# Scratch by halves of the stack, and negated maxima sent from GpSimd's queue

## The edit

The scratch has the half of the stack as its outermost dimension, so a half's rows of all slots lie together; each store is made in two, one for each half of the partitions; each load reads 48 contiguous rows. The two transfers of the negated maxima per step are issued by GpSimd, after the same waits, and `plan` places them in GpSimd's order.

```diff
-             ("d", ISSUE_US * 2, back))
+             ("g", ISSUE_US * 2, back))
...
-            step(("p_store", l, c, w), ("d", ISSUE_US * 3, [("g", ("p_split", l, c, w, 3))]))
+            step(("p_store", l, c, w), ("d", ISSUE_US * 6, [("g", ("p_split", l, c, w, 3))]))
...
-        SCR = {(l, c, w): nc.dram_tensor(f"scratch_parts{l}{c}{w}", [SLOTS, P, made(l, c, w)[1] * P], BF16).ap()
+        SCR = {(l, c, w): nc.dram_tensor(f"scratch_parts{l}{c}{w}", [2, SLOTS, HROWS, made(l, c, w)[1] * P], BF16).ap()
...
-        STORED = 16 * 2 * 3
+        STORED = 16 * 2 * 2 * 3
...
+                    elif s[0] == "turn":
+
+                        _, l, u, g = s
+                        i, (a0, na, _, _, part) = NTH_UNIT[l, u, g], UNITS[l][u]
+                        pool_waits.wait_ge("v_ring", sm, nth["v", s])
+                        if part == 1:
+                            pool_waits.wait_ge("t_scores", sm, latest("t", last_scores(l, u - 1, g)))
+                        rows = len(max_rows(l, u)) * NC_ROWS
+                        for e in range(2):
+                            at = HROWS * e + EXTRA + MAX_ROWS[max_rows(l, u)[0]]
+                            pool.dma_start(QS[at:at + rows, 2 * g:2 * g + 2, a0 * P:(a0 + na) * P],
+                                         CTS[e:4 * rows:2, i % 2, 0:na * P]).then_inc(sm[f"d_max{i % 2}"], 16)
...
                         for part, times in ((0, 3), (1, 2), (2, 1)):
-                            parts = PARTS[:, w, 0:times, 0:n]
-                            if w == 0:
-                                parts = PARTS[:, w, part, 0:n].unsqueeze(1).to_broadcast([P, times, n])
-                            sp.dma_start(SCR[l, c, w][at:at + times].rearrange("s p t -> p s t"), parts)\
-                                .then_inc(sm[f"d_scratch{l}{c}"], 16)
+                            for e in range(2):
+                                half = slice(HROWS * e, HROWS * (e + 1))
+                                parts = PARTS[half, w, 0:times, 0:n]
+                                if w == 0:
+                                    parts = PARTS[half, w, part, 0:n].unsqueeze(1).to_broadcast([HROWS, times, n])
+                                sp.dma_start(SCR[l, c, w][e, at:at + times].rearrange("s p t -> p s t"), parts)\
+                                    .then_inc(sm[f"d_scratch{l}{c}"], 16)
                             at += times
...
                                 sp.dma_start(to[at:at + EXTRA],
-                                             SCR[l, c, w].rearrange("s (e d m) t -> e s d m t", e=2, d=HD)[e]).then_inc(done, 16)
-                    elif s[0] == "turn":
...
+                                             SCR[l, c, w][e].rearrange("s (d m) t -> (s d) m t", d=HD)).then_inc(done, 16)
```

More of the change, by code:

```diff
@@ L340, in all_steps @@
             if part == 1:
-                ps.append(("d", ("turn", l, u - 1, g)))
+                ps.append(("g", ("turn", l, u - 1, g)))
             tail = is_ffn(l) and hi == (position(l, a) // 2 + 1) * 2 * P
@@ L349, in all_steps @@
         step(("turn", l, u, g), ("t", 0.06 * na, [("g", split)]),
-             ("v", 0.07 + 0.07 * na, [("d", ("turn",) + two)] if two else []),
-             ("d", ISSUE_US * 2, back))
+             ("v", 0.07 + 0.07 * na, [("g", ("turn",) + two)] if two else []),
+             ("g", ISSUE_US * 2, back))
         for kt, lo, n in pieces(l, u):
@@ L355, in all_steps @@
             for s in score_steps(l, u, g, kt):
-                step(s, ("t", 0.015 + s[6] * max(w, 64) / 2400, [("d", ("turn", l, u, g)), score_chain]),
+                step(s, ("t", 0.015 + s[6] * max(w, 64) / 2400, [("g", ("turn", l, u, g)), score_chain]),
                      ("s", 0.06 + s[6] * w / 1180, [("t", ("values",) + old)] if old else []))
@@ L466, in all_steps, with moves_turned @@
     return steps
+def moves_turned(op):
+    return op[0] == "g" and op[1][0] == "turn"
 def plan():
@@ L490, in length @@
     def length(op):
-        return ops[op][0] + (DMA_US if op[0] == "d" else SIGNAL)
+        return ops[op][0] + (DMA_US if op[0] == "d" or moves_turned(op) else SIGNAL)
     left = {op: len(us) for op, us in users.items()}
@@ L513, in plan @@
             for later in inside[name][1:]:
-                if later != "d":
+                if later != "d" and not moves_turned((later, name)):
                     needed[op] |= {d for d in ops[(later, name)][1] if d[1] != name}
@@ L554, in plan @@
         e, name = op
-        if name in bank and e == [k for k in inside[name] if k != "d"][-1]:
+        if name in bank and e == [k for k in inside[name] if k != "d" and not moves_turned((k, name))][-1]:
             banks.append(bank[name])
@@ L680, in macaron_kernel @@
             for s in order[e]:
+                if moves_turned((e, s)):
+                    continue
                 name = SIGNALS.get((e, s[0]), OTHERS.get(e))
```

## The program it belongs to

```python
def _L0_ffn_ref(x, ...):
    h = _rms(x, n1_w)
    q = _rms(heads(wq), qn_w); k = _rms(heads(wk), kn_w); v = heads(wv)
    scores = jnp.einsum('bhqd,bhkd->bhqk', q, k) * HD ** (-0.5)
    scores = jnp.where(causal[None, None], scores, -jnp.inf)
    attn = jax.nn.softmax(scores, axis=-1)
    ao = jnp.einsum('bhqk,bhkd->bhqd', attn, v)... @ wo.T
    x = x + ao                       # first 32 features of ao set to 0
    xf = _rms(x, n2_w)
    moe = wts[:, 0:1] * o0 + wts[:, 1:2] * o1 + wts[:, 2:3] * o2 + wts[:, 3:4] * o3
    return x + moe
x = x + 0.5 * _L0_ffn_ref(_layernorm(x), ...)
x = x + _L0_attn_ref(_layernorm(x), Wq, Wk, Wv, Wo)    # + slopes * rel, softmax, Wo
x = x + 0.5 * _L0_ffn_ref(_layernorm(x), ...)
```

## Where the time went without the edit

| | us |
|---|---|
| time, median of 3 runs | 670.05 (666.7 to 671.7) |
| the profiled execution's own time | 670.52 |
| its span on the slowest core | 668.7 |
| PE busy | 560.9 (84%) |
| DVE busy | 460.7 (69%) |
| ACT busy | 389.1 (58%) |
| POOL busy | 141.3 (21%) |
| transfers of 22.92 MB on the hardware queue | 14.3% of 16 engines' span |
| one maximum over scores on VectorE (L1057), mean | 0.634 |

### Its profile

How to read it: one execution, slowest core, us unless ns; L and a number is a source line. 1 busy time by engine, 2 the same in 40 slices (tenths; PEclk the granted TensorE clock), 3 DMA queues, 4 the chain that set the end, 5 groups by cost and what they waited for, 6 DMA issues and landing times.

```text
span 668.7 us, 12238 instructions; the slowest of 8 cores (659.3 to 668.7 us)
## 1 busy us (share of the span) xinstructions
PE 560.9 (84%) x4616; PEld 302.8 (45%) x4616; DVE 460.7 (69%) x1124; ACT 389.1 (58%) x719; POOL 141.3 (21%) x375
## 2 busy tenths in 40 slices
PE   0759829999999993689789999999997189899865
PEld 0534414666565643344223334445553145466544
DVE  4429818988989723599769889999851197686343
ACT  0425515688496882166657777667697058458621
POOL 4424402301314302021200010012131044131010
PEclk9669959999999997699989999999999599999969
DMA  8331420000000205121300000000004411100000
GB/s 145 135 102 42 137 55 3 2 2 2 3 3 5 79 17 96 30 70 27 91 5 3 2 2 2 2 2 2 3 8 105 98 37 49 27 3 3 10 0 9
DMA packets 36548, 23.71 MB, mean 35 GB/s; under 512 B 5400, under 2 KB 35336, under 8 KB 36360
## 3 DMA queue, kind: packets, MB, share of 16 engines
q1 hardware_dynamic: 36488, 22.92, 14.3%
HBM read 13.58 MB, written 8.91 MB: 34 GB/s over the span
## 4 chain that ended last, share of the span: by engine, by line
PE 69%; DMA 11%; DVE 8%; SPq 5%; issue 3%; POOL 2%; ACT 2%; POOLq 0%; DVEq 0%
PE PS L805 18%; PE PS L785 18%; PE PS L762 15%; DMA QS<-scratch_parts 8%; PE PS L908 7%; DVE NM L1057 5%; PE PS L917 3%; PE PS L740 2%; SPq L1435 2%; DMA X<-x 1%; DMA QS<-CTS 1%; PE PS L765 1%; PE PS L848 1%; PE PS L774 1%; SPq L1417 1%
## 5 line engine op out<-in xcount | busy, mean ns | idle before, releaser
L1057 DVE TENSOR_REDUCE NM<-PS 128x1 f32<-128x512 f32 (+1 forms) x544 | 312.5, 634 | 79.5 <-PE PS L765 44.6
L936 ACT ACTIVATE EXPS<-PS 128x512 f32<-128x512 f32 x496 | 270.3, 604 | 117.2 <-PE PS L785 114.1
L762 PE MATMUL PS<-KZ,QS 128*128 128x512 bf16 (+1 forms) x544 | 181.0, 376 | 44.2 <-DMA QS<-scratch_parts 28.8
L785 PE MATMUL PS<-QS,KZ 128*128 128x256 bf16 (+2 forms) x992 | 192.7, 277 | 17.0 <-DMA QS<-CTS 15.0
L805 PE MATMUL PS<-EXPS,V 128*32 128x256 f32 (+2 forms) x1984 | 155.9, 392 | 0.7 <-ACT EXPS L936 0.7
L785 PEld LDWEIGHTS PS<-QS,KZ 128*128 128x128 bf16 x992 | 76.3, 98 | 125.4 <-DVE NM L1057 32.4
L762 PEld LDWEIGHTS PS<-KZ,QS 128*128 128x128 bf16 x544 | 53.9, 101 | 94.6 <-issue 31.8
L805 PEld LDWEIGHTS PS<-EXPS,V 128*32 128x32 f32 x1984 | 40.6, 108 | 56.0 <-issue 47.2
L908 PE MATMUL PS<-HID,W 128*128 128x256 f32 x228 | 61.5, 414 | 5.1 <-ACT HID L1021 4.9
L1333 POOL CAST CT<-NM 128x8 bf16<-128x8 f32 (+2 forms) x44 | 8.6, 194 | 244.9 <-DVE NM L1068 112.8
L1319 POOL TENSOR_SCALAR_AFFINE_SELECT EXPS<-EXPS 128x512 f32<-128x512 f32 x48 | 30.3, 635 | 106.7 <-ACT EXPS L936 99.7
(11 more groups left out here) (116 smaller groups left out, 471.4 us busy)
## 6 DMA issues: line engine op xcount, KB each, us to landing
KZ<-scratch_parts SPq DMA_DIRECT2D x16, 192.0 KB
scratch_parts<-PARTS SPq DMA_DIRECT2D x15, 192.0 KB, 2.2
QS<-scratch_parts SPq DMA_DIRECT2D x14, 192.0 KB
scratch_parts<-PARTS SPq DMA_DIRECT2D x18, 128.0 KB, 2.4
W<-weights SPq DMA_DIRECT2D x1, 2050.0 KB, 17.3
QS<-query_rows SPq DMA_DIRECT2D x6, 256.0 KB, 12.9
KZ<-scratch_parts SPq DMA_DIRECT2D x4, 384.0 KB
scratch_parts<-PARTS SPq DMA_DIRECT2D x3, 384.0 KB, 3.2
```

The source lines that it names most:

```text
L762: last = pe.matmul(to[:, 0:hi - lo], QS[:, h // 2, a * P:(a + 1) * P], KZ[:, h % 2, h // 2, lo:hi], start=True, stop=not tail)
L785: last = pe.matmul(to[:, k * n * P:(k + 1) * n * P], KZ[:, h % 2, h // 2, kt * P:(kt + 1) * P], QS[:, h // 2, lo * P:(lo + n) * P], start= ...
L936: act.activation(exps(l, u, g, kt)[:, j:j + many, :], ring_bank(s, many * n).rearrange("p (j n) -> p j n", j=many), ACT.Exp).then_inc(sm[" ...
L1057: dve.tensor_reduce(NM[:, i % 2, (lo - k0 * P) // BANK, a - a0, j:j + 1], ring_bank(s, hi - lo), AXX, ALU.max, negate=True).then_inc(sm["v ...
```

## Expected

Bound mostly by TensorE and VectorE's maxima, by transfers at layer starts and late chunks; loads 28 and queue 8 (36 us) less, stores 8 and GpSimd/order 3 more, clock 5 less: net 30 less, 640 us, range 623 to 658.

## Timing with the edit

Faster: a run takes 1.1% less time than it did.

The changed kernel took 662.87 us (median of 4 runs, 661.48 to 665.42) beside 670.88 us for the kernel before (median of 4): a ratio of 0.9889, 95% interval 0.9858 to 0.992. That is 8 us less, where 30 had been forecast. The ratios of this document are to the kernel before as it ran on the same chip. They leave out the executions in which the cores of one die showed a lower granted clock than the others and took some per cent longer, so a ratio can differ a little from that of the medians.

A forecast was written before the change was run, and what follows sets the result against it.

The forecast's parts named there:

- loads (28 less): Scratch load waits on the chain: 18 us become 8, 14.6 become 8, three others together 25 become 13; about 28 us less.
- What bounds the starts of layers and chunks: Layer starts and late query chunks: bound by transfers, query-stack loads 7.6% of the chain, about 51 us, on six engines.
- At an unchanged rate per engine, some 260 GB/s: Scratch loads of 48 rows: shared by all sixteen engines, 94/0.36 gives some 260 GB/s; transfer waits shrink to under half.
- The forecast took 10 us from the start of the second layer and 6.6 from that of the third: Load waits at layer starts: the 18 us at 255 to 273 become 8, the 14.6 us at 517 become 8.
- The gains at three late or first chunks: The other three load waits on the chain: some 25 us together become 13.
- Split stores, "1 to 2 us on the chain at each of five chunks": Chunk stores: 12 issues instead of 6, where 6 took 4.1 us; 1 to 2 us at each of five chunks, 8 us more.
- The maxima's queue, 8 us: Negated maxima at 86 us: 9.3 us to arrive behind loads; own queue and shorter loads give back about 8 us.
- The rival that GpSimd's issues (580 ns each) and waits would cost 1 us for each of 44 steps: GpSimd's transfers and in-order waits: 44 groups lose 1 us or more each, store issues eat the rest; 680 us; slower 0.08.
- "The order of all engines shifts; I put 3 us on that": GpSimd waits for VectorE's copy, issues 88 small transfers, and all engines' order shifts: 3 us more.
- The clock, 5 us back: Work after load gaps: granted clock stood at 0.50 in a gap; shorter gaps leave less work at lower clock, 5 us less.

## Review

### Why the prediction was wrong

The forecast was 640 us, 30 us less; the time fell by 8. The sum was made of loads (28 less), the maxima's queue (8 less), stores (8 more), GpSimd and the order (3 more) and the clock (5 less).

The main cause is that the loads did not become as fast as the engines that were added: with 2.5 times the share of busy engines the rate rose 1.3 times, from 95 to 125 GB/s, where some 260 had been forecast. The split stores then cost more than their 8 us. Both are measured in a kernel that has the whole change but in which every engine issues in the order of the kernel before (the old order, against the new one of the changed kernel). It took 663.12 us (0.9867), much as the changed kernel did (662.87, 0.9889), so about 20 us of the forecast were missing with no new order at all.

**What bounds the starts of layers and chunks: right.** The prediction said that PE waits there for loads and that a load runs on six engines. PE did wait there for loads, and a load of slots ran at a share near 6 of 16 (0.36). With only the scratch's slots outermost again, so that each load reads 6 slots of 8 rows, the changed kernel took 697.71 us and not 662.87, so the way a load is spread does matter. The Trainium skill, in "DMA: Bandwidth & Descriptors", section "Why a DMA increments its semaphore by 16 and not by 1", says that a transfer runs on the largest number of engines up to 16 that divides the outermost sizes of both its sides. By that rule 6 slots against 48 rows give 6 engines and 48 against 48 give 16. The shares in stretches with loads alone, 0.36 and 0.40 and then 1.02, agree.

**"At an unchanged rate per engine, some 260 GB/s": the step that failed, and the main cause.** In the wait before the second layer, with the whole change in the old order, the engines' share rose from 0.40 to 1.02 and the rate only from 95 to 125 GB/s; before the third layer, where stores were under way too, it went from 0.56 and 124 to 1.16 and 145. Per unit of share the rate halved, from 238 to 123 GB/s and from 221 to 125. The stretches before the second layer, first of the kernel before and then of the change in the old order:

```profile
256.50:269.40 12.90, 0.00 (x0) 0.00 (x0) 0.35 (x1) 0.00 (x0) 1.47 (x3) 0.54 0.40 95
```

```profile
253.20:261.10 7.90, 0.00 (x0) 0.00 (x0) 0.35 (x1) 0.00 (x0) 0.82 (x2) 0.50 1.02 125
```

The forecast took 10 us from the start of the second layer and 6.6 from that of the third; the time from SP's first issue to PE's first matmul got 4.3 and 4.0 us shorter. The gains at three late or first chunks, 2.5 to 3.1 us from the first load to PE, are near the 4 that were forecast for each. In all the loads gave some 17 us, not 28.

So something other than the number of engines sets the rate of these loads. What it is was not isolated. It is not what 16 engines can move in this kernel: on the same core of the same run, in a stretch that mostly loads the weights (2050 KB onto all 128 partitions, 16 KB to each), the same share went with 332 GB/s:

```profile
12.00:18.00 6.00, 3.56 (x10) 2.55 (x10) 4.02 (x4) 1.54 (x4) 5.85 (x6) 1.00 1.03 332
```

The scratch loads differ from that one in at least two ways: they write 48 partitions, and in runs of 512 or 1024 bytes. The Trainium skill, in "SBUF — State Buffer", section "Door 1: The DMA port swizzle", says that the rate depends on how many of 16 ports the partitions reach, and that partitions 0 to 63 reach one half of them. Each load here writes 48 partitions of one half of the stack, which would put a ceiling on it that more engines do not lift. The section's own measurement for partitions 0 to 63 is 196 GB/s, more than the 125 to 148 here, so the ports alone do not give the figure. No run here moved the same bytes to other partitions or in longer runs, so both stay arguments.

**Split stores, "1 to 2 us on the chain at each of five chunks": mis-sized where it hurts.** A store issue took 0.61 to 0.65 us of SP, and 12 of them about 7.8 us. With the order held, the first load came 9.1 to 9.4 us after the first store, where it had been 4.6 to 5.2. That is 4 to 4.5 us more at the first chunk and at the last chunks of the second and third layer, some 13 us together and more than the loads gave back there. In the new order, and with loads by slots, whole stores against split ones measured 2.0% of the time of the kernel before, 13 us. The forecast had 8.

**The maxima's queue, 8 us: right.** PE's wait for these rows in the first layer fell from 14.85 to 6.58 us with the whole change in the old order. With the negated maxima sent from SP again and all else as in the changed kernel, the time was 672.35 us (1.0021) where the changed kernel has 0.9889: the queue is worth 1.3%, 9 us. The rival that GpSimd's issues (580 ns each) and waits would cost 1 us for each of 44 steps did not come.

**"The order of all engines shifts; I put 3 us on that": a term without a row behind it, and it is no single number.** The kernel before with nothing changed but the order of its engines took 692.66 us (1.0328), 22 us more. With the change's instructions the new order cost nothing in the end (0.9889 against 0.9867 in the old order). And in the order that the plan makes when one of its estimates is left as it was, they took 677.83 us (1.0101). So the price of an order depends on the instructions, from 0 to 3%. That it came to nothing here is a balance and no absence of cost. On core 0 the new order left PE 25 us of waiting for loads and for the maxima's rows, where the old order left 43 and the kernel before had 56. The gain went elsewhere, above all in the second layer: from its first load, issued at 243.1 us in both, to the end of PE's wait for the third layer's loads took 285 us in the new order and 273 in the old. There TensorE issues maxima alone, VectorE paces it at 0.6 us each, and 25 us hold 125 matmuls where 149 had stood.

**The clock, 5 us back:** no run took it by itself, and it stays open. The mean granted clock, as the medians of the two dies, rose from 0.925 and 0.924 to 0.929 and 0.942, and to 0.950 and 0.944 with the change in the old order.

With one order for both kernels the account is: loads about 17 us less, stores about 13 more at three chunks, the queue about 8 less, together 12 of the 30 that were forecast. PE's waits for loads and for the maxima's rows fell by 13 us in the trace, and the time by 9 (0.9867, interval 0.9807 to 0.9927). The layout half of the change without the queue, in an order of its own, took 668.57 us (0.9982), no faster than before.

### What to carry to other kernels

A transfer spread over more engines need not gain in proportion: here 2.5 times the share brought 1.3 times the rate. Before dividing a wait by the number of engines, look for a stretch where all engines are busy with a transfer of the same kind, the same partitions and lengths of run, and read its rate; a large load in the same trace would have misled (332 GB/s against 125). Then look what stands ahead of the transfer in the same issuing queue, since the issues that pay for the new layout come right there. Where a planner orders the engines from estimates, any edit of its input is a second change with a price of its own (0 to 3% here). Hold the order fixed, as by merging the moved steps at their planned times, before crediting or blaming the edit.

### What the runs showed of the hardware that was not expected

- Loads of 48 partitions from scratch, spread over 16 engines, gave 125 to 148 GB/s at a share of 1.02 to 1.16; spread over six they gave 95 GB/s at 0.40. The load of the weights onto 128 partitions gave 332 GB/s at 1.03.
- SP's issue of a load stayed near 0.6 us with 16 engines (0.59 to 0.62 in most), where with six engines the last load of a chunk held SP for 1.6 to 4.5 us. That an issue waits there until earlier ones have drained is a reading that no run tested.
- The same instructions in another order of the engines took 3.3% longer (692.66 us).
- GpSimd issued its small transfers at 580 ns each, less than the 0.73 us that SP needed for them.
